# Layer-2 sums of even tiles in the bank of the ranks' product, and that product behind the phase's second tile

## The edit

Even tiles put their layer-2 sums into columns 256 to 511 of RB, odd tiles into Y as before. Layer 2 of tile j now waits for the combination of tile j - 2 instead of tile j - 1; for an even tile it also waits until VectorE has read the ranks of the last product ahead of it. `rank` writes columns 0 to 251 of RB and now stands behind the later tiles of its phase; it waits for the combination of the last even tile in RB.

```diff
+        def Y_of(j):
+            return RB[:, 2 * P:4 * P] if j % 2 == 0 else Y[:, 0:2 * P]
+
+        def ranks_before(j):
+            k = phase_of.get(j + 1, KP + 4)
+            own = 1 if k % N == 3 and 7 <= k < KP + 4 else 0
+            return len([i for i in range(7, min(k, KP + 3) + 1) if i % N == 3]) - own
...
-                nc.vector.scalar_tensor_tensor(o_part[:, :], Y[:, 0:P], xj[:, m, GLO:GLO + 1], xj[:, m, 0:P], ALU.mult, ALU.add) \
+                nc.vector.scalar_tensor_tensor(o_part[:, :], Y_of(j)[:, 0:P], xj[:, m, GLO:GLO + 1], xj[:, m, 0:P], ALU.mult, ALU.add) \
...
-                nc.vector.scalar_tensor_tensor(o[:, k, :], Y[:, P:2 * P], xj[:, m, GHI:GHI + 1], o_part[:, :], ALU.mult, ALU.add) \
+                nc.vector.scalar_tensor_tensor(o[:, k, :], Y_of(j)[:, P:2 * P], xj[:, m, GHI:GHI + 1], o_part[:, :], ALU.mult, ALU.add) \
...
-            def rank(s):
+            def rank(s, even):
...
+                if even >= 0:
+                    pe.wait_ge(o_ready, even + 1)
                 pe.wait_ge(hot_ready, s + 1)
...
             def layer2(j):
                 pe.wait_ge(gelu_done, j + 1)
-                if j >= 1:
-                    pe.wait_ge(o_ready, j)
-                else:
+                if j >= 2:
+                    pe.wait_ge(o_ready, j - 1)
+                if j % 2 == 0:
+                    pe.wait_ge(place_ready, ranks_before(j))
+                    pe.wait_ge(run_ready, ranks_before(j))
+                if j == 0:
...
                 for j in slots[k][:1]:
                     job_slot(j)
-                if k % N == 3 and k >= 7:
-                    rank((k - 7) // N)
                 for j in slots[k][1:]:
                     job_slot(j)
+                if k % N == 3 and k >= 7:
+                    rank((k - 7) // N, max([j - 1 for i in range(k + 1) for j in slots[i] if j >= 1 and j % 2 == 1], default=-1))
```

More of the change, by code:

```diff
@@ L1081, in layer2 @@
                     pe.wait_ge(ones3_ready, 2)
-                nc.tensor.matmul(Y[:, 0:2 * P], ones3_bf[:, :], b2_of(j), start=True, stop=False)
+                nc.tensor.matmul(Y_of(j), ones3_bf[:, :], b2_of(j), start=True, stop=False)
                 for i in range(2):
                     for c in range(C):
-                        last = nc.tensor.matmul(Y[:, i * P:(i + 1) * P], h[:, j % 2, i, c, :], w2_of(j, i, c),
+                        last = nc.tensor.matmul(Y_of(j)[:, i * P:(i + 1) * P], h[:, j % 2, i, c, :], w2_of(j, i, c),
                                                 start=False, stop=(i == 1 and c == C - 1))
```

## The program it belongs to

```python
x = x + gnn(layernorm(x), adj, W, b, alpha)          # norm_adj @ x @ W.T + b, per graph
xn = layernorm(layernorm(x)) * gamma + beta          # 16,384 tokens x 128
logits = xn @ Wr + br                                # 8 experts
top_vals, top_idx = top_k(logits, 2)
w = softmax(top_vals)
for e in range(8):
    h = gelu(xn @ W1[e] + b1[e])                     # 128 -> 256
    y += (h @ W2[e] + b2[e]) * w_full[..., e, None]  # 256 -> 128
x = x + y
```

## Baseline

| what | value |
|---|---|
| median of three runs | 548.84 us |
| profiled execution, its time | 550.01 us |
| profiled execution, its span | 548.3 us |
| TensorE busy | 475.1 us (87%) |
| ScalarE busy | 386.8 us (71%) |
| VectorE busy | 376.6 us (69%) |
| GpSimd busy | 361.1 us (66%) |
| mean granted clock of TensorE | 0.945 |

### One profiled run, no edit

The page is one execution under the profiler, slowest core; times in us unless marked ns, Lnnn a source line. Parts: engine busy times, 40 slices in busy tenths (PEclk is TensorE's granted clock), DMA queues, the critical chain, the costliest instruction groups (busy, mean ns, idle before and its releaser), DMA issues. The chain is left out here.

```text
span 548.3 us, 16020 instructions
## 1 busy us (share of the span) xinstructions
PE 475.1 (87%) x3834; PEld 444.9 (81%) x3834; DVE 376.6 (69%) x1912; ACT 386.8 (71%) x1635; POOL 361.1 (66%) x380
## 2 busy tenths in 40 slices
PE   5776666679899999999898998978989999999990
PEld 5755554568899999999898988978989999999980
DVE  3659788998899999989897796855444443444430
ACT  2668676579698898988787877744756666676650
POOL 1704888877868888887878887777764444444541
PEclk8779788879999999999999999988999999999995
DMA  8929633277999989897997959689799988888000
GB/s 223 255 59 213 174 110 97 73 253 212 365 342 313 350 242 358 261 362 242 317 295 239 346 151 359 200 296 331 246 281 282 277 252 250 262 249 255 13 3 7
DMA packets 113060, 129.07 MB, mean 235 GB/s; under 512 B 15730, under 2 KB 75537, under 8 KB 112968
## 3 DMA queue, kind: packets, MB, share of 16 engines
q1 hardware_dynamic: 103120, 110.30, 66.1%
q0 software_dynamic: 9088, 17.60, 9.0%
q10 hardware_dynamic: 760, 0.15, 0.1%
HBM read 105.97 MB, written 23.84 MB: 237 GB/s over the span
## 5 line engine op out<-in xcount | busy, mean ns | idle before, releaser
L446 POOL DMA_INDIRECT out_dram<-o,xj x156 | 154.5, 990 | 97.4 <-DVE o L888 67.8
L606 ACT ACTIVATE h<-H,wj 128x128 f32<-128x128 f32 x512 | 146.0, 370 | 52.6 <-PE H L1063 52.0
L438 POOL DMA_INDIRECT pair_lists<-x1e,row_no x128 | 125.0, 976 | 47.8 <-issue 32.3
L1063 PE MATMUL H<-xjT,wj 128*128 128x128 f32 x1024 | 137.0, 277 | 0.0
L1085 PE MATMUL Y<-wj,h 128*128 128x128 f32 x1024 | 136.5, 276 | 0.0
L1063 PEld LDWEIGHTS H<-xjT,wj 128*128 128x128 f32 x1024 | 126.2, 194 | 0.0
L1085 PEld LDWEIGHTS Y<-wj,h 128*128 128x128 f32 x1024 | 125.6, 193 | 0.4
L885 DVE SCALAR_TENSOR_TENSOR o_part<-Y,xj 128x128 f32<-128x128 f32 x156 | 54.5, 349 | 94.9 <-PE Y L1085 76.8
L572 ACT ACTIVATE squares<-x1e 128x128 f32<-128x128 f32 x128 | 50.7, 406 | 28.9 <-DVE x1e L734 28.9
L1023 PE MATMUL UB<-V,xT 128*128 128x146 f32 x256 | 47.8, 312 | 14.8 <-ACT xT L537 14.8
L888 DVE SCALAR_TENSOR_TENSOR o<-Y,xj,o_part 128x128 f32<-128x128 f32 x156 | 54.8, 351 | 5.5
(11 more groups left out here) (149 smaller groups left out, 766.5 us busy)
## 6 DMA issues: line engine op xcount, KB each, us to landing
wj<-w_table SPq DMA_DIRECT2D x256, 289.0 KB
xj<-pair_lists SPq DMA_DIRECT2D x156, 70.0 KB
xt<-in_x_dram SPq DMA_DIRECT2D x32, 256.0 KB, 6.2
at<-in_adj_dram SPq DMA_DIRECT2D x32, 256.0 KB, 6.2
out_dram<-o,xj POOLq DMA_INDIRECT x156
pair_lists<-x1e,row_no POOLq DMA_INDIRECT x128
pair_lists<-pad_rows SPq DMA_DIRECT2D x29, 70.0 KB, 4.5
W_raw<-in_L_ffn_W_dram SPq DMA_DIRECT2D x1, 1024.0 KB, 9.1
```

The source lines that it names most:

```text
L438: nc.gpsimd.indirect_dma_start(out=lists[:, :], out_offset=bass.IndirectOffsetOnAxis(ap=row_no[:, p, t:t + 1], axis=0), in_=x1e[:, p, t, : ...
L446: nc.gpsimd.indirect_dma_start(out=out_rows, out_offset=bass.IndirectOffsetOnAxis(ap=xj[:, j % NX, TOK:TOK + 1].bitcast(U32), axis=0), in_ ...
L606: last = nc.scalar.activation(h[:, j % 2, i, c, :], H[j % 2][:, n * P:(n + 1) * P], ACT.Gelu, bias=b1_of(j, i, c))
L1063: last = nc.tensor.matmul(H[j % 2][:, n * P:(n + 1) * P], w1_of(j, i, c), xjT[:, j % 2, :], start=True, stop=True)
```

## Measured

Faster: a run takes 0.84% less time than it did.

| kernel | median, us | profiled execution, its time and span, us |
|---|---|---|
| before | 548.91 | 550.01, 548.3 |
| changed | 544.26 (543.93 to 544.56) | 543.93, 542.2 |

The ratio is 0.9916, with a 95% interval of 0.989 to 0.9942: 4.65 us faster, outside the range of 545.0 to 552.0 us. The profile's line of busy times shows little change on any engine (TensorE 475.1 us before and 469.0 after, the others 0.3 to 3.1 us less).

The account below looks back on a forecast made before the run. The prediction took GpSimd to pace graphs and tiles together, and TensorE to be fully busy in the tiles alone. Its sum was 548.8 - 1.5 + 1.5 + 0.5 = 549.3 us; it predicted 549.2 us, range 545.0 to 552.0.

Parts of the forecast that it names:

- In the tiles alone TensorE is busy for 60.00 of 60 us, so nothing can be won there: Stretch of tiles alone: TensorE has no idle time, so the second bank gains nothing there.
- GpSimd paces the stretch of graphs and tiles together, and a second bank brings nothing there: Graphs and tiles together: GpSimd's unchanged work fills steps of 25.38 and 25.25 us; middle steps gain nothing.
- What the second bank saves behind a stall of VectorE is given back at the next transpose: Graphs and tiles together: TensorE does one layer 2 (about 1.2 us) during a stall, then stops for VectorE's scaled input.
- The late ranks' product costs 1 to 2 us on GpSimd and 0.5 us at the end: Early mixed stretch: later row numbers delay GpSimd 1 to 2 us; after the last product, TensorE loses about 1 us.
- The last step keeps 1 to 2 us: Last step of graphs and tiles together: without GpSimd work to pace it, a gain of 1 to 2 us stays.
- The one way to a faster kernel that was priced, 539 us: Mixed stretch: TensorE sets the pace, 13 stalls give back 10 us; faster by over 0.5% had chance 0.20.

## Looking back

### Why the prediction was wrong

The prediction was 549.2 us (its own sum gives 549.3), most likely no change beyond half a per cent; measured were 544.26 us against 548.91, 0.8% faster.

**The main cause of the outcome.** In the stretch of tiles alone, behind about 412 us, the kernel before ran on a loop through the single bank Y: layer 2, two additions on VectorE, the next layer 2. It took 2.086 us a tile (104.29 us for 50 tiles), and TensorE's own work takes 2.005 us (100.25 us for the same 50 with two banks). That is 4.0 us over 50 tiles, and 1.1 us more over the last five, where TensorE has less to do and the loop alone held it. With the second bank for these tiles alone, and all else as before, the kernel took 544.78 us, the whole gain. A copy between the two additions set them 0.14 us further apart: with one bank the period grew by 0.14 us (556.70 us in all), with two by nothing.

**The step that failed** is "In the tiles alone TensorE is busy for 60.00 of 60 us, so nothing can be won there". The step took busy matmuls for proof that TensorE waits for nothing. The busy time of matmuls is modelled, and one matmul's end overlaps the next one's start (each lasts 0.27 us and they start 0.11 us apart), so a wait of up to about 0.15 us between two of them leaves no idle time. The wait for Y was 0.09 us a tile. Three signs of it stood in the trace before. The weight loads were busy for 57.62 of 60 us, and they rose to 59.64 with the change. Layer 2 started 0.98 us after layer 1, where the same eight matmuls took 0.89 us from the start of layer 2 to the next transpose. And the last tiles kept 2.09 us each though TensorE had up to 0.92 us idle in them. On the first of these signs the Trainium skill has a rule, in "Perfetto Trace Analysis", section "Identifying the Most-Contended Engine": matmul busy time is not a good measure of how close TensorE is to its roofline, and the busy share of the weight loads, beside the share of peak arithmetic, is to be used instead. The trace agrees: before and after it has 60.00 and 60.00 us by the matmuls, 57.62 and 59.64 us by the weight loads.

**GpSimd paces the stretch of graphs and tiles together, and a second bank brings nothing there.** This held for the change as a whole. TensorE's 14.2 us of waiting for Y went, yet the last norm power of GpSimd started at 359.07 us in place of 360.31, and the traces differed by 1.2 us before the first tile already. With 1.65 us more work on GpSimd in each of 11 steps the kernel took 15.8 us longer. What the second bank alone, without the later product, does there was not measured.

**What the second bank saves behind a stall of VectorE is given back at the next transpose.** This held in four places. Before, 10.7 of the 14.2 us stood about 2.5 us behind a wait of VectorE for GpSimd's second power, as the prediction said. After, TensorE waits for the input that VectorE scales, 15.3 us in 14 places (0.2 us before), but only 4.7 us of it, in four places, stand behind such a stall. The other ten, 10.6 us, stand behind the late ranks' product, a wait that the prediction didn't have.

**The late ranks' product costs 1 to 2 us on GpSimd and 0.5 us at the end** (the prediction's text has about 1 us for the end, its sum 0.5). For the whole change this was too much: GpSimd's wait for row numbers went from 4.2 to 4.5 us. For the move alone it was far too little. Moved alone, with one bank, it made the kernel 14 us slower (562.84 us): VectorE's wait for it (21.3 us in all) delays the emptying of Y, TensorE waits 18.2 us for Y, and GpSimd 19.2 us for row numbers. In the trace of that run, 16.6 us longer than the trace before, 9.0 us go with six steps in which TensorE's granted clock fell to 0.50 for some microseconds behind that wait; such a step took 26.80 us, and one with the same wait and the clock at 1.00 took 25.34. With two banks TensorE goes on meanwhile, and the clock stayed at 1.00 there. Between the products at about 154 us and at about 250 us a step took 23.5 us before and 24.05 us after, and GpSimd's step of some 25 us covered that.

**The last step keeps 1 to 2 us.** The traces don't show it: tile 80 was 2.2 us ahead, tile 100 only 0.9 us, no more than the start. Between them VectorE waits for rows that are still on their way (7.6 us in six places, 5.8 in five before), and that wait ended at 408.61 us in place of 409.21. It also took back what the tiles from about 382 to 397 us had gained with 2.00 us each in place of 2.09.

**The range.** The one way to a faster kernel that was priced, 539 us, put the gain in the stretch of graphs and tiles together. None was priced for the tail, and so the range ended at 545.0 us.

### What to carry to other kernels

Where matmuls follow each other closely, don't take a busy share of 100% for proof that TensorE sets the pace. Add up the loop through each buffer that has a single copy (from one write through its reader to the next write), and compare it with the period and with the spacing of the same matmuls elsewhere: here 2.085 us against 2.00. The Trainium skill says the same from the other side, in "Perfetto Trace Analysis", section "Matmuls": independent groups should rotate through the banks, so that emptying one overlaps the next; this trace agrees in the tiles alone, with 0.08 us a tile, and shows no gain from the whole change where GpSimd sets the pace.

A change of two parts should be read stretch by stretch and part by part: here one part, the late product, cost 14 us by itself among graphs and tiles together, the other took that back, and the gain of the whole came from the tiles alone, where the list of waits showed none for Y. And where steps of one run differ in length, look at the granted clock before all of it is put down to a wait.

### What the runs showed of the hardware

The trace gives a copy of 128 columns on VectorE 0.23 us with one bank and 0.31 us with two, but put between two dependent additions it lengthened their distance by 0.14 us only in both (0.39 to 0.53 us): what it added to the chain was less than its duration in the trace.

TensorE's modelled rows can hide a repeated wait of 0.09 us entirely. In 60 us of the tail 520 matmuls and 541 matmuls both gave 60.00 us of busy time, at a granted clock of 1.00 in both.

TensorE's granted clock fell to 0.50 after a wait of 1.96 us in one step, and stayed at 1.00 after a wait of 1.97 us behind the same instructions in the next (the run with the late product and one bank). The fall cost 1.46 us of that step (26.80 against 25.34 us); layer 1 took 1.92 us at the lower clock and 1.06 us at the full one.
